# Loads and stores in 256 KB pieces, paced by the matmul engine: a chunked attention block on one Trainium2 core

## The chip, the cores and the metric

The kernel runs on one core of a Trainium2 chip. The metric is the device time of one execution in microseconds (us), and the number compared is the median of several runs.

## The reference

The input is a context of 16 batches x 256 channels x 2048 tokens in float32, and a residual x of the same shape. Queries, keys and values are all projections of the context (256x256 weights and biases); attention with 8 heads of 32 channels works within chunks of 64 tokens; its output is projected again, masked and added to x, and each channel of a batch is normalised over its 2048 tokens:

```python
attn = softmax(einsum('bnqhd,bnkhd->bnhqk', qh, kh) * scale + mask_bias)   # 64 x 64 per chunk and head
out  = einsum('bnhqk,bnkhd->bnqhd', attn, vh) @ W_out.T + b_out
out  = out.transpose(0, 2, 1) * masks + x
return (out - mean(out, axis=2)) * rsqrt(var(out, axis=2) + 1e-5)
```

## The kernel before

The work is one software pipeline, unrolled in full. A step is 128 tokens (two chunks), a unit is 512 tokens (four steps), a batch is four units, so there are 256 steps and 64 units. `all_steps` (L118) calls each engine's own `step` for i from -13 to 277, and `At.item(lag, period, ...)` (L79) says which item a step handles: an item with period 4 comes once a unit, and its lag places it before (negative) or after the step that makes its scores. Every engine runs its own list in program order and waits on semaphores that count finished items.

In step i the matmul engine PE does, in this order: the scores of step i (four mask matmuls L698, then 48 small ones L707, which raise `scored`), the attention output of step i-4 (48 small ones, L730), the transposes of the probabilities of step i-3 (L744), one of the four Q and K projections of the unit that is five steps ahead (six matmuls of 512 columns, L671 through `project`, which raise `qk_proj`), and then, on odd steps, half a unit of V (L789, `v_proj`), on even steps half of an output projection (L671 again, `y_proj`). Each projection is made of three passes over a half-precision pair (high and low part), so DVE, ACT and POOL split every operand in two: ACT takes the high part, DVE or POOL the rest. DVE also does the row maxima and sums (L573, L579, L586), POOL multiplies the probabilities by the inverse sum (L441) and adds x (L401, tile `z_sb`); it waits for x only at the first half of a unit (L399). When a batch's four units are in `z_sb`, DVE aggregates, POOL makes `rstd` and `shift` (L413 to L419), and ACT writes the normalised tiles (L529) into `out_tiles`, which lie over `w_rows` and `w_t`, the space of the weights.

All loads and stores are issued by SP (L346 to L376), which computes nothing. In a step it can issue, in this order: the context of a unit (L331, 512 KB, lag -13), a mask row spread over 128 partitions (L364, 256 KB, lag -4), the x of a unit (L368, 512 KB, lag 7), and a finished output unit (L375, 512 KB; four of them a batch, on even steps). SP waits only for the buffer to be free (`ctx_lo_done`, `y_masked`, `z_done`) and, before a store, for ACT to have written the tile (`out_done`). Nothing else holds it: as soon as a buffer is free and its own earlier entries are through, it issues whatever follows in its list, even if that belongs to later steps. The context and x have two buffers each, the masks five. The context is read by ACT at step lag -8 (L454), the mask by DVE at lag -2 (L638), x by POOL at lag 12.

Of the kernel before, what the change touches and what calls it, by code (L numbers as in the profile page):

```python
# [39 lines left out]
N, C, T = 16, 256, 2048  # L40
HEADS, CHUNK = 8, 64
DH = C // HEADS
G = C // P
# [5 lines left out]
MASKS = 5  # L49
# [74 lines left out]
def build(nc, x, ctx_in, masks, w_in, b_in, w_out, b_out, out):  # L124
    es = ExitStack()
    with es:
# [135 lines left out]
        def ctx_load_of(at):  # L262
            return at.item(-13, 4, UB, UNITS)
# [8 lines left out]
            return at.item(-2, 4, UB, UNITS)  # L272

        def x_load_of(at):
            return at.item(7, 4, UB, UNITS)

        def rstd_of(at):
            return at.item(28, SB, 1, N)
# [40 lines left out]
        @block.sync  # L319
        def _(sp):  # L320
            ctx_v = ctx_in.rearrange("n (g p) t -> n p g t", p=P)
            x_v = x.rearrange("n (g p) t -> n p g t", p=P)
            out_v = out.rearrange("n (g p) t -> n g p t", p=P)

            def tokens(v):
                t0 = v % UB * UNIT
                return slice(t0, t0 + UNIT)

            def load_context(at):
                v = ctx_load_of(at)  # L330
                sp.dma_start(ctx_raw[v % 2][:, :, :], ctx_v[at.b + v // UB, :, :, tokens(v)]) \  # L331
                  .then_inc(ctx_loaded[v % 2], 16)

            for k, m in enumerate(W_ORDER):
                if m == W_OUT:
                    src = w_out.rearrange("(t p) c -> p t c", p=P)
                else:
                    src = w_in.rearrange("(m t p) c -> m p t c", p=P, t=G)[m, :, :, :]
                sp.dma_start(w_rows[:, m * G:(m + 1) * G, :], src).then_inc(w_loaded[k], 16)
                if k == 0:  # L340
                    load_context(At(0, FIRST))
            sp.dma_start(b_in_col[:, :], b_in.rearrange("(t p) -> p t", p=P)).then_inc(b_loaded, 16)
            sp.dma_start(b_out_col[:, :], b_out.rearrange("(t p) -> p t", p=P)).then_inc(b_loaded, 16)
            registers = [sp.alloc_register(f"wait{k}") for k in range(5)]

            def step(at):  # L346
                waits = []
                v_ctx, v_mask, v_x = ctx_load_of(at), mask_load_of(at), x_load_of(at)
                if v_ctx is not None:

                    waits.append((ctx_lo_done, UB * G, (v_ctx - 1) * G, 1))
                if v_mask is not None:

                    waits.append((y_masked, UB * G, (v_mask - MASKS + 1) * G, 1))
                if v_x is not None:

                    waits.append((z_done, UB * G, (v_x - 1) * G, 1))
                wait_all(sp, at, waits, registers)
                if v_ctx is not None and not first_unit(at, v_ctx):
                    load_context(at)  # L360
                if v_mask is not None:
                    v = v_mask
                    row = masks[at.b + v // UB, :, tokens(v)]
                    sp.dma_start(mask[v % MASKS][:, :], row.to_broadcast([P, UNIT])) \  # L364
                      .then_inc(mask_loaded[v % MASKS], 16)
                if v_x is not None:
                    v = v_x
                    sp.dma_start(x_sb[v % 2][:, :, :], x_v[at.b + v // UB, :, :, tokens(v)]) \  # L368
                      .then_inc(x_loaded[v % 2], 16)
                bv = out_of(at, 1)  # L370
                if bv is not None:
                    n, v = bv

                    wait(sp, at, out_done, UB * G, n * UB * G + (v + 1) * G)
                    sp.dma_start(out_v[at.b + n, :, :, tokens(v)].rearrange("g p t -> p g t"), out_tiles[v]) \  # L375
                      .then_inc(stored[v], 16)  # L376

            all_steps(sp, step)

            for s in stored:  # L380
                sp.wait_ge(s, 16 * N + 16)

        @block.gpsimd
        def _(pool):
            pool.memset(ident[:, :], 0.0).then_inc(ident_zeroed, 1)
            for tile, value in ((minus_half, -0.5), (minus_one, -1.0), (eps, EPS)):
                pool.memset(tile[:, :], value).then_inc(consts_ready, 1)
            pool.wait_ge(ident_zeroed, 1)
            pool.affine_select(out=ident[:, :], in_=ident[:, :], compare_op=ALU.not_equal, fill=1.0, base=0,
                               pattern=[[-1, P]], channel_multiplier=1).then_inc(consts_ready, 1)  # L390

            def step(at):
                y = y_of(at, 2)
                if y is not None:
                    v, g = y // G, y % G

                    wait(pool, at, y_masked, UB * G, y + 1)
                    if g == 0:
                        wait(pool, at, x_loaded[v % 2], UB // 2, v // 2 + 1, 16)  # L399
                    wait(pool, at, out_done, UB * G, y - 2 * UB * G + 1)  # L400
                    pool.tensor_tensor(z_sb[v // UB % 2][:, v % UB, g, :], y_sb[:, :], x_sb[v % 2][:, g, :], ALU.add) \  # L401
                        .then_inc(z_done, 1)

                w = v_of(at, 1)
                if w is not None:
                    wait(pool, at, v_hi_done, SB // 2, w + 1)
                    pool.tensor_tensor(v_part(w, LO), v_whole[:, :, :], v_part(w, HI), ALU.subtract).then_inc(v_lo_done, 1)  # L407
                n = rstd_of(at)
                if n is not None:

                    wait(pool, at, aggregated, 1, n + 1)
                    wait(pool, at, out_done, UB * G, n * UB * G)
                    pool.tensor_tensor(var_eps[:, :], mean_var[:, :, 1], eps[:, :], ALU.add).then_inc(rstd_chain, 1)  # L413
                    wait(pool, at, rstd_chain, 1, n + 1)
                    pool.tensor_tensor(rstd[:, :], var_eps[:, :], minus_half[:, :], ALU.pow).then_inc(rstd_done, 1)
                    wait(pool, at, rstd_done, 3, 3 * n + 1)
                    pool.tensor_tensor(shift[:, :], mean_var[:, :, 0], rstd[:, :], ALU.mult).then_inc(rstd_done, 1)
                    wait(pool, at, rstd_done, 3, 3 * n + 2)
                    pool.tensor_tensor(shift[:, :], shift[:, :], minus_one[:, :], ALU.mult).then_inc(rstd_done, 1)  # L419
                h = o_of(at, 1)  # L420
                if h is not None:
                    v, cols = h // 2, slice(256 * (h % 2), 256 * (h % 2) + 256)

                    wait(pool, at, o_hi_done, SB // 2, h + 1)
                    pool.tensor_tensor(o_lo[v % 2][:, :, cols], o_whole[h % 2][:, :, :],  # L425
                                       o_hi[v % 2][:, :, cols], ALU.subtract).then_inc(o_lo_done, 1)
                v = ctx_split_of(at, 1)
                if v is not None:

                    wait(pool, at, ctx_hi_done, UB, v + 1)  # L430
                    for ci in range(G if v else 1):
                        wait(pool, at, ctx_hi_done, UB, v + 1)
                        pool.tensor_tensor(ctx_lo[v % 2][:, ci, :], ctx_raw[v % 2][:, ci, :],  # L433
                                           ctx_hi[v % 2][:, ci, :], ALU.subtract).then_inc(ctx_lo_done, 1)
                r = scores_of(at, 1)
                if r is not None:

                    wait(pool, at, inv_done, SB, r + 1)
                    p3 = probs[r % 4][:, :].rearrange("p (a k) -> p a k", k=CHUNK)
                    inv = row_inv[r % 4][:, :].unsqueeze(2).to_broadcast([P, 8, CHUNK])  # L440
                    pool.tensor_tensor(p3, p3, inv, ALU.mult).then_inc(normed, 1)  # L441
            all_steps(pool, step)

        @block.scalar
        def _(act):
            for s in stored:
                act.sem_inc(s, 16)

            def split_context(at):
                v = ctx_split_of(at)  # L450

                wait(act, at, ctx_loaded[v % 2], UB // 2, v // 2 + 1, 16)
                wait(act, at, v_proj, SB // 2, 2 * (v - 1))
                nc.scalar.activation(ctx_hi[v % 2][:, :, :], ctx_raw[v % 2][:, :, :], ACT.Copy) \  # L454
                    .then_inc(ctx_hi_done, 1)
# [16 lines left out]
            def step(at):  # L472
# [50 lines left out]
                if bv is not None:  # L523
                    n, v = bv

                    wait(act, at, rstd_done, 3, 3 * n + 3)
                    wait(act, at, stored[v], 1, n + 1, 16)
                    for g in range(G):
                        nc.scalar.activation(out_tiles[v][:, g, :], z_sb[n % 2][:, v, g, :], ACT.Identity,  # L529
                                             bias=shift[:, g:g + 1], scale=rstd[:, g:g + 1]).then_inc(out_done, 1)  # L530
# [301 lines left out]
```

## Time and profile before

| What | us |
|---|---|
| median of three runs (1181.45 to 1190.78) | 1190.73 |
| the profiled execution's own time | 1191.74 |
| its span, first to last instruction | 1189.9 |

The engines are PE (matmul; PEld is its weight load), DVE, ACT, POOL, and SP, whose queue is written SPq. Views of the profile group instructions by source line, list what each engine waited for, and follow the chain of work that ended last. "issue" as the reason of a wait means that the engine waited for nothing that the profile shows: no semaphore, no operand. The DMA view lists three queues: q1 carries what the kernel issues, q8 and q14 carry instructions.

### The profile page before, as it was taken

What the parts mean: (1) busy time and instruction counts of PE and PEld (TensorE: products, weight loads), DVE (VectorE), ACT (ScalarE), POOL (GpSimd) and SP (SyncE); (2) the same over time, 40 slices, a digit from 0 to 9 for tenths busy, and PEclk for the clock granted to TensorE, in tenths of its full rate; (3) what the DMA queues carried; (4) which work ended last, traced back from release to release, by engine and by line L of the source; (5) the groups of instructions that cost most, each with busy time, mean ns of one, the idle gap of its engine ahead of it and who ended that gap; (6) DMA issues with size and microseconds to landing.
All of it is one profiled execution on the core that took longest, in us unless ns stands there. A gap on an engine that the chain in (4) does not pass through costs nothing.

```text
span 1189.9 us, 68067 instructions
## 1 busy us (share of the span) xinstructions
PE 1116.5 (94%) x30488; PEld 741.1 (62%) x30488; DVE 1028.4 (86%) x1906; ACT 852.8 (72%) x1482; POOL 887.2 (75%) x840
## 2 busy tenths in 40 slices
PE   7999999999999989999999899999999989899983
PEld 4666666666666666666666566666666656566651
DVE  4989989998998989889889898888988879888993
ACT  5766776777778677776777767767776767767764
POOL 3777877877787777767778777777768767787773
PEclk9999999999999999999999999999999999999997
DMA  4222142324315324242233223233242332423213
GB/s 125 82 84 92 63 148 91 115 96 128 119 56 162 87 88 127 68 142 92 83 127 109 101 92 125 86 127 105 70 145 82 110 105 70 147 85 105 92 57 143
DMA packets 63875, 122.87 MB, mean 103 GB/s; under 512 B 5216, under 2 KB 6240, under 8 KB 63584
## 3 DMA queue, kind: packets, MB, share of 16 engines
q1 hardware_dynamic: 63584, 118.51, 30.6%
q8 instruction: 241, 3.95, 1.3%
q14 instruction: 50, 0.41, 0.1%
HBM read 84.94 MB, written 33.55 MB: 100 GB/s over the span
## 4 chain that ended last, share of the span: by engine, by line
PE 92%; issue 4%; DVE 1%; ACT 1%; POOL 1%; DMA 0%; ACTq 0%; SPq 0%; DVEq 0%; POOLq 0%
PE ring_bank L671 41%; PE ring_bank L789 14%; PE t_bank L744 13%; PE o_bank L730 10%; PE s_bank L707 8%; PE s_bank L698 5%; DMA w_rows<-in_L_xattn_W_in_dram 0%; POOL z_sb L401 0%; DVE probs L586 0%; ACT w_t L529 0%; DVE row_max L573 0%; DVE y_sb L610 0%; DVE row_sum L579 0%; ACT w_rows L529 0%; DVE q_sb L566 0%
## 5 line engine op out<-in xcount | busy, mean ns | idle before, releaser
L441 POOL TENSOR_TENSOR probs<-probs,row_inv 128x512 f32<-128x512 f32 x256 | 273.6, 1069 | 112.1 <-DVE row_inv L593 111.8
L486 ACT ACTIVATE pt_hi<-t_bank 128x512 f16<-128x512 f32 x256 | 154.0, 601 | 240.9 <-PE t_bank L744 240.8
L573 DVE TENSOR_REDUCE row_max<-s_bank 128x8 f32<-128x512 f32 x256 | 176.0, 687 | 62.3 <-PE s_bank L707 61.5
L407 POOL TENSOR_TENSOR v_sb<-v_whole,v_sb 128x512 f16<-128x512 f32 x128 | 148.2, 1158 | 94.3 <-ACT v_whole L480 94.3
L598 DVE TENSOR_TENSOR pt_lo<-t_bank,pt_hi 128x512 f16<-128x512 f32 x256 | 167.2, 653 | 37.2 <-ACT pt_hi L486 36.9
L433 POOL TENSOR_TENSOR ctx_lo<-ctx_raw,ctx_hi 128x512 f16<-128x512 f32 x127 | 145.4, 1166 | 61.5 <-ACT ctx_hi L454 61.5
L401 POOL TENSOR_TENSOR z_sb<-y_sb,x_sb 128x512 f32<-128x512 f32 x128 | 162.8, 1272 | 19.9 <-DVE y_sb L610 19.9
L586 DVE TENSOR_TENSOR probs<-s_bank,row_max 128x512 f32<-128x512 f32 x256 | 174.4, 681 | 0.0
L579 DVE TENSOR_REDUCE row_sum<-probs 128x8 f32<-128x512 f32 x256 | 173.1, 676 | 0.0
L744 PE MATMUL t_bank<-ident,probs 128*128 128x128 f32 x1024 | 168.8, 288 | 4.1 <-issue 3.8
L518 ACT ACTIVATE probs<-probs 128x512 f32<-128x512 f32 x256 | 162.7, 636 | 2.7 <-DVE probs L586 2.7
L730 PE MATMUL o_bank<-pt_hi,v_sb 64*32 64x64 f16 x8192 | 134.0, 194 | 27.8 <-issue 24.1
L707 PE MATMUL s_bank<-k_sb,q_sb 32*64 32x64 f16 x12288 | 145.4, 191 | 12.2 <-issue 12.0
L671 PE MATMUL ring_bank<-ctx_hi,w_lo 128*128 128x512 f16 x512 | 153.6, 382 | 0.6 <-issue 0.6
L425 POOL TENSOR_TENSOR o_lo<-o_whole,o_hi 128x512 f16<-128x512 f32 x128 | 154.2, 1205 | 0.0
L671 PE MATMUL ring_bank<-ctx_hi,w_hi 128*128 128x512 f16 x512 | 153.6, 382 | 0.1
L671 PE MATMUL ring_bank<-ctx_lo,w_hi 128*128 128x512 f16 x512 | 153.2, 381 | 0.0
L707 PEld LDWEIGHTS s_bank<-k_sb,q_sb 32*64 32x64 f16 x12288 | 141.7, 106 | 13.9 <-issue 13.8
L730 PE MATMUL o_bank<-pt_lo,v_sb 64*32 64x64 f16 x4096 | 124.8, 192 | 1.6 <-issue 1.3
L566 DVE SCALAR_TENSOR_TENSOR k_sb<-ring_bank,b_in_col,k_sb 128x512 f16<-128x512 f32 x128 | 94.4, 737 | 34.8 <-ACT k_sb L509 34.4
L509 ACT ACTIVATE k_sb<-ring_bank,b_in_col 128x512 f16<-128x512 f32 x128 | 88.9, 694 | 45.7 <-PE ring_bank L671 45.4
L730 PEld LDWEIGHTS o_bank<-pt_hi,v_sb 64*32 64x32 f16 x8192 | 92.4, 90 | 43.1 <-issue 28.7
(62 smaller groups left out, 2185.7 us busy)
## 6 DMA issues: line engine op xcount, KB each, us to landing
ctx_raw<-in_ctx_dram SPq DMA_DIRECT2D x64, 512.0 KB, 4.9
x_sb<-in_x_dram SPq DMA_DIRECT2D x64, 512.0 KB, 5.7
mask<-in_mask_Bx1x_ff_dram SPq DMA_DIRECT2D x64, 256.0 KB, 5.7
out_dram<-w_rows SPq DMA_DIRECT2D x32, 512.0 KB, 3.1
out_dram<-w_t SPq DMA_DIRECT2D x32, 512.0 KB, 3.2
w_rows<-in_L_xattn_W_in_dram SPq DMA_DIRECT2D x3, 256.0 KB, 5.5
w_rows<-in_L_xattn_W_out_dram SPq DMA_DIRECT2D x1, 256.0 KB, 6.2
b_in_col<-in_L_xattn_b_in_dram SPq DMA_DIRECT2D x1, 3.0 KB, 5.1
```

What stands on the lines that cost most here:

```text
L401: pool.tensor_tensor(z_sb[v // UB % 2][:, v % UB, g, :], y_sb[:, :], x_sb[v % 2][:, g, :], ALU.add) \
L441: pool.tensor_tensor(p3, p3, inv, ALU.mult).then_inc(normed, 1)
L518: nc.scalar.activation(probs[r % 4][:, :], probs[r % 4][:, :], ACT.Exp, scale=1.0 / Q_GAIN).then_inc(exp_done, 1)
L573: dve.tensor_reduce(by_row(row_max[r % 2]), s_rows(), AX.X, ALU.max).then_inc(max_done, 1)
L579: dve.tensor_reduce(row_sum[r % 2][:, :], p3, AX.X, ALU.add).then_inc(sum_done, 1)
L586: dve.tensor_tensor(p4, s_rows(), by_row(row_max[r % 2]).unsqueeze(3).to_broadcast([P, 2, 4, CHUNK]), ALU.subtract).then_inc(shifted, 1)
L598: dve.tensor_tensor(pt_lo[r % 2][:, :], t_bank[:, :], pt_hi[r % 2][:, :], ALU.subtract) \
L671: ins = nc.tensor.matmul(dst, w[:, w_block(matrix, co, ci), :], a[:, ci, :], start=k == 0 and ci == 0, stop=k == 2 and ci == G - 1)
L707: ins = nc.tensor.matmul(dst[:, g, c, :], q_sb[v % 2][rows, g, a, chunk], k_sb[v % 2][rows, g, b, chunk], start=False, stop=k == 2, skip_g ...
L730: ins = nc.tensor.matmul(o_tile(c, g, r % 2)[head, :], v_sb[w % VS][rows, r % 2, part, P * g + head.start:P * g + head.stop], pt[r % 2][ro ...
L744: ins = nc.tensor.transpose(t_bank[:, k * P:(k + 1) * P], probs[r % 4][:, k * P:(k + 1) * P], ident[:, :])
L789: ins = nc.tensor.matmul(dst.rearrange("p (a c) -> p a c", a=G), c[v % 2][:, ci, t0:t0 + P], wv, start=k == 0 and ci == 0, stop=k == 2 and ...
```

## The change

The context and x loads are each cut into two DMAs of 256 KB (one per group g of 128 channels), and so are the stores; the mask is 256 KB already. In a step SP now has three places. Before the first it waits until PE has finished the scores of this step, before the second until PE has finished this step's Q or K projection, and after the second until it has finished V or the output projection. At the first place go the context's first half, the mask and x's first half; at the second the second halves of context and x and the store's first half; at the third the store's second half. x is loaded at lag 9 instead of 7, so in another step than the context. Semaphores that count DMAs go up by 32 a tile where they went up by 16, the first of two stores waits only for its own half of the tile, and the registers of the combined waits are gone.

```diff
--- before.py
+++ after.py
@@ -272,7 +272,7 @@
             return at.item(-2, 4, UB, UNITS)
 
         def x_load_of(at):
-            return at.item(7, 4, UB, UNITS)
+            return at.item(9, 4, UB, UNITS)
 
         def rstd_of(at):
             return at.item(28, SB, 1, N)
@@ -326,9 +326,9 @@
                 t0 = v % UB * UNIT
                 return slice(t0, t0 + UNIT)
 
-            def load_context(at):
+            def load_context(at, g):
                 v = ctx_load_of(at)
-                sp.dma_start(ctx_raw[v % 2][:, :, :], ctx_v[at.b + v // UB, :, :, tokens(v)]) \
+                sp.dma_start(ctx_raw[v % 2][:, g, :], ctx_v[at.b + v // UB, :, g, tokens(v)]) \
                   .then_inc(ctx_loaded[v % 2], 16)
 
             for k, m in enumerate(W_ORDER):
@@ -338,47 +338,67 @@
                     src = w_in.rearrange("(m t p) c -> m p t c", p=P, t=G)[m, :, :, :]
                 sp.dma_start(w_rows[:, m * G:(m + 1) * G, :], src).then_inc(w_loaded[k], 16)
                 if k == 0:
-                    load_context(At(0, FIRST))
+                    for g in range(G):
+                        load_context(At(0, FIRST), g)
             sp.dma_start(b_in_col[:, :], b_in.rearrange("(t p) -> p t", p=P)).then_inc(b_loaded, 16)
             sp.dma_start(b_out_col[:, :], b_out.rearrange("(t p) -> p t", p=P)).then_inc(b_loaded, 16)
-            registers = [sp.alloc_register(f"wait{k}") for k in range(5)]
 
             def step(at):
-                waits = []
-                v_ctx, v_mask, v_x = ctx_load_of(at), mask_load_of(at), x_load_of(at)
+                v_ctx, v_mask, v_x, bv = ctx_load_of(at), mask_load_of(at), x_load_of(at), out_of(at, 1)
+                if v_ctx is not None and first_unit(at, v_ctx):
+                    v_ctx = None
+                r, j = scores_of(at), qk_of(at)
+                w, y = v_of(at), y_of(at)
+
+                def store(g):
+                    n, v = bv
+                    wait(sp, at, out_done, UB * G, n * UB * G + v * G + g + 1)
+                    sp.dma_start(out_v[at.b + n, :, :, tokens(v)].rearrange("g p t -> p g t")[:, g, :],
+                                 out_tiles[v][:, g, :]).then_inc(stored[v], 16)
+
+                if r is not None:
+
+                    wait(sp, at, scored, SB, r + 1)
                 if v_ctx is not None:
 
-                    waits.append((ctx_lo_done, UB * G, (v_ctx - 1) * G, 1))
-                if v_mask is not None:
-
-                    waits.append((y_masked, UB * G, (v_mask - MASKS + 1) * G, 1))
-                if v_x is not None:
-
-                    waits.append((z_done, UB * G, (v_x - 1) * G, 1))
-                wait_all(sp, at, waits, registers)
-                if v_ctx is not None and not first_unit(at, v_ctx):
-                    load_context(at)
+                    wait(sp, at, ctx_lo_done, UB * G, (v_ctx - 1) * G)
+                    load_context(at, 0)
                 if v_mask is not None:
                     v = v_mask
                     row = masks[at.b + v // UB, :, tokens(v)]
+
+                    wait(sp, at, y_masked, UB * G, (v - MASKS + 1) * G)
                     sp.dma_start(mask[v % MASKS][:, :], row.to_broadcast([P, UNIT])) \
                       .then_inc(mask_loaded[v % MASKS], 16)
                 if v_x is not None:
                     v = v_x
-                    sp.dma_start(x_sb[v % 2][:, :, :], x_v[at.b + v // UB, :, :, tokens(v)]) \
+
+                    wait(sp, at, z_done, UB * G, (v - 1) * G)
+                    sp.dma_start(x_sb[v % 2][:, 0, :], x_v[at.b + v // UB, :, 0, tokens(v)]) \
                       .then_inc(x_loaded[v % 2], 16)
-                bv = out_of(at, 1)
+                if j is not None:
+
+                    wait(sp, at, qk_proj, SB, j + 1)
+                if v_ctx is not None:
+                    load_context(at, 1)
+                if v_x is not None:
+                    v = v_x
+                    sp.dma_start(x_sb[v % 2][:, 1, :], x_v[at.b + v // UB, :, 1, tokens(v)]) \
+                      .then_inc(x_loaded[v % 2], 16)
                 if bv is not None:
-                    n, v = bv
-
-                    wait(sp, at, out_done, UB * G, n * UB * G + (v + 1) * G)
-                    sp.dma_start(out_v[at.b + n, :, :, tokens(v)].rearrange("g p t -> p g t"), out_tiles[v]) \
-                      .then_inc(stored[v], 16)
+                    store(0)
+                if w is not None:
+
+                    wait(sp, at, v_proj, SB // 2, w + 1)
+                elif y is not None:
+                    wait(sp, at, y_proj, UB * G, y + 1)
+                if bv is not None:
+                    store(1)
 
             all_steps(sp, step)
 
             for s in stored:
-                sp.wait_ge(s, 16 * N + 16)
+                sp.wait_ge(s, 32 * N + 32)
 
         @block.gpsimd
         def _(pool):
@@ -396,7 +416,7 @@
 
                     wait(pool, at, y_masked, UB * G, y + 1)
                     if g == 0:
-                        wait(pool, at, x_loaded[v % 2], UB // 2, v // 2 + 1, 16)
+                        wait(pool, at, x_loaded[v % 2], UB // 2, v // 2 + 1, 32)
                     wait(pool, at, out_done, UB * G, y - 2 * UB * G + 1)
                     pool.tensor_tensor(z_sb[v // UB % 2][:, v % UB, g, :], y_sb[:, :], x_sb[v % 2][:, g, :], ALU.add) \
                         .then_inc(z_done, 1)
@@ -444,12 +464,12 @@
         @block.scalar
         def _(act):
             for s in stored:
-                act.sem_inc(s, 16)
+                act.sem_inc(s, 32)
 
             def split_context(at):
                 v = ctx_split_of(at)
 
-                wait(act, at, ctx_loaded[v % 2], UB // 2, v // 2 + 1, 16)
+                wait(act, at, ctx_loaded[v % 2], UB // 2, v // 2 + 1, 32)
                 wait(act, at, v_proj, SB // 2, 2 * (v - 1))
                 nc.scalar.activation(ctx_hi[v % 2][:, :, :], ctx_raw[v % 2][:, :, :], ACT.Copy) \
                     .then_inc(ctx_hi_done, 1)
@@ -524,7 +544,7 @@
                     n, v = bv
 
                     wait(act, at, rstd_done, 3, 3 * n + 3)
-                    wait(act, at, stored[v], 1, n + 1, 16)
+                    wait(act, at, stored[v], 1, n + 1, 32)
                     for g in range(G):
                         nc.scalar.activation(out_tiles[v][:, g, :], z_sb[n % 2][:, v, g, :], ACT.Identity,
                                              bias=shift[:, g:g + 1], scale=rstd[:, g:g + 1]).then_inc(out_done, 1)
```

## Rows read from the trace of the kernel before

**Rows 1.** The page's first part, PE: busy us, share, count.
```profile
PE 1116.5 (94%) x30488; PEld 741.1 (62%) x30488; DVE 1028.4 (86%) x1906; ACT 852.8 (72%) x1482; POOL 887.2 (75%) x840
```

**Rows 2.** Waits of PE, 60 to 1140: waited for, us, times, longest.
```profile
PE o_bank L730 <- issue: 25.1, 20, 3.3
PE s_bank L707 <- issue: 11.8, 16, 2.1
PE t_bank L744 <- issue: 3.8, 2, 2.1
```

**Rows 3.** Everything of L698 (mask matmuls): duration ns, first and last start.
```profile
L698 PE MATMUL s_bank<-masked,neg_w x1024: 292/292/293, 21.8 to 1154.3; 32*64 32x256 bf16 x171
```

**Rows 4.** Chain that ended last, a clean stretch: start, us, what.
```profile
1067.67 2.59 PE ring_bank L671 x12
...
1070.49 0.39 PE s_bank L707 x48
...
1071.94 1.29 PE ring_bank L671 x6
1073.24 1.31 PE ring_bank L789 x12
...
1076.23 2.59 PE ring_bank L671 x12
```

**Rows 5.** Engines by window, a whole clean batch: busy, clock, DMA share, GB/s.
```profile
221.00:289.40 68.40, 67.59 (x1897) 45.08 (x1895) 62.81 (x117) 52.34 (x92) 54.47 (x52) 1.00 0.33 106
```

**Rows 6.** The same chain, its idle pieces around 964 and 1020 to 1040.
```profile
964.05 3.33 issue
...
1019.89 1.24 issue
...
1025.68 0.33 issue
...
1039.27 1.61 issue
```

**Rows 7.** Engines by window, after the longest stall (PEclk is third last).
```profile
967.00:970.40 3.40, 3.02 (x33) 1.76 (x33) 0.69 (x1) 0.60 (x1) 2.01 (x2) 0.50 0.03 10
```

**Rows 8.** SP's issues, 1020 to 1034: start, us to issue, line, DMA.
```profile
1020.91 0.38 SPq L375 DMA_DIRECT2D out_dram<-w_rows  x1
1031.42 0.38 SPq L375 DMA_DIRECT2D out_dram<-w_t  x1
1031.90 1.21 SPq L331 DMA_DIRECT2D ctx_raw<-in_ctx_dram  x1
1033.16 0.51 SPq L368 DMA_DIRECT2D x_sb<-in_x_dram  x1
1033.71 0.47 SPq L364 DMA_DIRECT2D mask<-in_mask_Bx1x_ff_dram  x1
```

**Rows 9.** DMA queues in 1032.6 to 1038.3: every queue that moved.
```profile
q1 hardware_dynamic: 862, 1.66, 93.8%
```

**Rows 10.** The same in 1038.3 to 1039.5, q8's row.
```profile
q8 instruction: 1, 0.02, 5.1%
```

**Rows 11.** Page, the instruction queue over the whole span: packets, MB, share.
```profile
q8 instruction: 241, 3.95, 1.3%
```

**Rows 12.** DMAs of L375 (store), then L368 (x): issue to landing.
```profile
DMA to landing us min/median/max: 2.7/3.1/4.4
...
DMA to landing us min/median/max: 3.9/5.7/7.8
```

**Rows 13.** Timeline: PE's Q/K projection of step 249, POOL's first reading of x of unit 60.
```profile
1135.01 0.59 PE L671 MATMUL ring_bank<-ctx_lo,w_hi 128*128 128x512 f16 x2
...
1145.16 1.27 POOL L401 TENSOR_TENSOR z_sb<-y_sb,x_sb 128x512 f32<-128x512 f32 x1 [0.17 <-DVE y_sb L610]
```

**Rows 14.** Timeline of the end: SP's last store of batch 14, POOL on unit 63.
```profile
1171.82 0.37 SPq L375 DMA_DIRECT2D out_dram<-w_t  x1
...
1174.55 1.26 POOL L401 TENSOR_TENSOR z_sb<-y_sb,x_sb 128x512 f32<-128x512 f32 x1 [1.33 <-DVE y_sb L610]
```

## The prediction

> **What bounds the kernel now.** I read the busy shares first. PE is at work for 1116.5 of 1189.9 us [rows 1], and no other engine is as near to the whole span: DVE has 1028.4, POOL 887.2. So a gain must come out of PE's idle time, or out of stretches where PE runs slowly. Next the waits of PE, from 60 to 1140 us so that start and end stay out. Every one over a rounding error has "issue" as its reason: 25.1 + 11.8 + 3.8 = 40.7 us, in 38 stops of up to 3.3 us [rows 2]. PE waits for no engine here, for no buffer and for no load.
>
> The same number comes out of the pace. The first mask matmul starts at 21.8 and the last at 1154.3 [rows 3], which is 255 steps in 1132.5 us. In a clean stretch the projections of two steps later start 1076.23 - 1067.67 = 8.56 us later [rows 4], so 4.28 us a step. A whole batch can run so: a window of 16 steps, 68.4 us, has PE busy for 67.59, while 106 GB/s move as in the mean batch [rows 5]; DVE has 62.81 in it and POOL 54.47, so both keep up. 255 x 4.28 = 1091.4, and 1132.5 - 1091.4 = 41.1 us of excess. That is the sum of the stops (40.7), give or take rounding, and a little that the clock took: after the longest stop (3.33 us at 964.05 [rows 6]) the granted clock was 0.50, the 1.2 GHz level, for 3.4 us [rows 7].
>
> What does PE wait for? Take the stop of 1.61 us at 1039.27 [rows 6]. Ahead of it SP issued store, context, x and mask between 1031.42 and 1034.2 [rows 8]: 1792 KB at once. From 1032.6 to 1038.3 the kernel's own queue q1 is at 93.8%, and no other queue has moved anything [rows 9]. In the next 1.2 us queue q8 moves one packet of some 16 KB [rows 10]; PE goes on at 1039.27 + 1.61 = 1040.88, some 1.5 us later. Over the whole run q8 moves 241 packets [rows 11], and PE and PEld have 30488 instructions each [rows 1]: 3.95 MB over 60976 is 65 bytes apiece, 253 instructions a packet. So q8 brings PE's instructions in blocks of about one step's length (1132/241 = 4.7 us apart), and PE stands still when one that fell due in a burst of data comes only after it. The stops are those of instruction supply.
>
> The Trainium skill speaks against this reading. "Runtime: NRT & Kernel Launch", Instruction fetch mechanics, has the instructions refilled in 16 KiB blocks by a queue of their own, and calls the cost of crossing a block "mostly hidden"; "DMA: Bandwidth & Descriptors", Queues, rings and completion order, has each DMA engine take turns between its queues packet by packet, so that a block would not have to sit out a burst. By the two the gain would be nothing (rival 1). The block size agrees with this trace (3.95 MB in 241); the taking of turns does not: no q8 packet in 5.7 us of burst, one right behind it [rows 9, 10].
>
> **The change part by part.**
>
> *Pieces and pacing.* A piece holds the DMA engines for: at the rate of the burst, 1.66 MB in 5.7 us or 291 GB/s [rows 9], 0.26 MB takes 0.9 us. The places in a step are PE's scores, projection, and V or output projection; the clean step ends them at 1070.88, 1073.23 and 1074.55 [rows 4], and the next scores end 4.28 after the first, so they lie 2.4, 1.3 and 0.6 us apart, and no place gets more than one piece, since context and x come on odd steps (lag -13, lag 9), mask and stores on even ones. The longest row of pieces is mask, store, store within one step, the last two perhaps touching: 1.8 us. The burst of [rows 8] held its block for over 5.7 us and cost 1.61, so up to about 4 us would have cost nothing by that stop alone. But a block that comes late makes the next one tight: after the stop of 1.24 us at 1019.89, the second one of 0.33 us at 1025.68 followed one store of 512 KB only, issued at 1020.91 [rows 6, 8]. So a delay of 1.5 us is not always free; one of 0.9 us mostly is. For what is left of the 41.1 us the bounds are 0 (no piece ever costs) and 21 us (each of 64 units has one stop like the small one, 0.33 us). I take 5 us, near the lower end, as PE is idle for only 0.8 us in a whole batch with all its bursts [rows 5]. Gain: 41.1 - 5 = 36.1 us, clock included, as it fell behind stops only.
>
> *More issues on SP.* Seven pieces a unit of 17.1 us instead of four DMAs at 0.4 to 0.5 us each [rows 8] make 3.5 us. SP has nothing else to do; free, between 0 and 0.
>
> *New waits on SP.* Queued behind them are only its own later DMAs. The context has five steps from its load to ACT (21 us), the mask two to DVE (8 us) against landings of 3.9 to 7.8 us for 512 KB in a burst [rows 12]. Hidden. With the pacing gone as cover, the price would be an ACT or DVE wait in every unit.
>
> *x two steps later.* This is the tight one. Unit 60's second piece will go out when the projection of step 249 ends, 1135.01 + 0.59 = 1135.6; POOL reads x at 1145.16 [rows 13]: 9.56 us, and a 512 KB load landed in 5.7 us, at worst 7.8 [rows 12]. Hidden in steady state, by 1.8 us even in the worst row. At the end it is not. With no scores and no projections left, PE's last steps are short. x of unit 63 now stands behind the store of step 260, whose second half goes out at 1171.82 [rows 14], so its pieces go at about 1172.2 and 1172.7. A load lands after 3.9 us at the least for 512 KB [rows 12]; I take 3.5 for a half, so 1176.2, where POOL read it at 1174.55 [rows 14]. That is 1.7 us late (0 to 5, by landings from under 1.9 to 6.5), and all of it shows, as the batch's statistics, scales and last stores follow.
>
> *The last stores* gain by halves: the first goes out when half its tile is done, and the last has 256 KB to move, 0.7 us less at the rate above (0 to 0.9).
>
> *The start.* One more issue of 0.4 to 0.5 us ahead of the second weight matrix; the transfers there wait for each other anyway. 0 to 0.5, I take 0.
>
> Sum on the profiled execution: 1191.74 - 36.1 + 1.7 - 0.7 = 1156.6 us. The median of the runs stands 1.0 us below that execution, so I forecast 1156. (One of the three runs was at 1181.45, so the stops vary by some 9 us between executions; with fewer of them this should shrink.)
>
> **The rivals.**
>
> 1. *The stops are not the transfers' doing, or a block's delay does not come from the length of a burst.* For it: "issue" names no cause, and there are 38 stops [rows 2] in 64 units that all have a burst. This is what the pages above would make of it. Against it: [rows 9, 10], and the stops always some 1.5 us behind a late block. Time: 1191 to 1193, the 1.7 us of the end included.
>
> 2. *Half a cure.* The blocks are tight even without a burst, and 448 pieces meet 241 blocks far more often than 64 bursts did. If each unit loses 0.33 us, 21 us are left: 1191.74 - 41.1 + 21 + 1 = 1172.
>
> 3. *Slower: pieces make every block late.* The place is PE, at each block's end; the price is the small stop of 0.33 us [rows 6], now at each of 241 blocks, as a piece goes out in nearly every place and a block never gets back its lead: 80 us, so 1191.7 - 41.1 + 80 = 1230. It decides from 41.1/241 = 0.17 us a block on. Against it: pieces take 0.9 us of every 2.4, so more than half of the blocks meet none.
>
> **How the numbers follow.** Forecast (up to 1166) 0.70, half a cure (1166 to 1179) 0.14, no effect (1179 to 1203) 0.09, slower 0.07. This kernel's measurement tells a change of about 1% (12 us) from none. Faster by over 1%: 0.70 + 0.14 = 0.84; same 0.09; slower 0.07. The range goes from 1191.74 - 41.1 - 0.7 - 1 = 1148.5, all stops gone and x in time, up to 1177, which takes in most of rival 2; about 0.18 is left out.
>
> **What would show it.** The profile after should have: PE's "issue" waits between 60 and 1140 us at 5 us or so instead of 40.7, none over 1 us; first to last mask matmul in about 1096 us instead of 1132.5; q8 still 241 packets, and no 6 us without one; DMA traffic spread, with the same bytes; no 0.50 in the clock in the middle; POOL waiting for x_sb once, near the end, for 1 to 2 us. Wrong in the cause: issue waits still near 40 us with single pieces around them. Wrong in the cover: POOL's L401 or ACT's L454 waiting for DMAs all along. DVE would be next in line at 62.8 of 68.4 us a batch; if waits for L586 or L598 appear on PE, the pace of 4.28 us was not only PE's own.

## The result, and the profile after

The median went from 1190.76 to 1144.78 us (four runs each), a ratio of 0.9628 with a 95% interval of 0.9569 to 0.9688: 46 us less, where 35 were forecast, and below the low end of the range (1148.5). The profiled execution took 1147.79 us, with a span of 1145.8.

The page's first part of the changed kernel, against [rows 1]: PE's busy time is 9 us less, its idle time 35 us less (73.4 to 38.2).

```profile
PE 1107.6 (97%) x30488; PEld 739.2 (65%) x30488; DVE 1029.1 (90%) x1906; ACT 850.7 (74%) x1482; POOL 885.1 (77%) x840
```

The waits of PE in it, from 60 to 1110 us (waited for, us, times, longest), against [rows 2]:

```profile
PE s_bank L718 <- DVE probs L606: 1.6, 2, 0.9
PE o_bank L750 <- issue: 1.3, 3, 0.6
PE s_bank L727 <- issue: 0.7, 1, 0.7
PE t_bank L764 <- issue: 0.6, 1, 0.6
```

The stops of 40.7 us are down to 2.6 (the DVE wait comes after 1090 us, in the last steps, which have no Q or K projection). The instruction queue moves what it did:

```profile
q8 instruction: 240, 3.93, 1.4%
```

Read packet by packet between 70 and 1090 us, q8's 16 KB blocks started over 6.5 us apart 34 times in the kernel before, and never in this one (6.3 at most).

The place of the stops in the instruction stream ties them to these blocks. The trace has 61688 instructions of PE: 30488 matmuls, 30488 weight loads, and 712 that only its sequencer handles, which the prediction left out when it found 253 to a packet. They fill 241 blocks of 256, as many as q8 moved packets. Numbered from 0 in each block of 256, all 39 "issue" stops of the kernel before between 60 and 1110 us end at instruction 193, 194 or 195 of a block, and so do the 5 of the changed kernel and those of every other run below, 203 stops in 13 profiles. Each of the 39 ended 2.2 to 3.0 us after q8 had started on a block.

A window over 16 steps of the changed kernel, against [rows 5] (span, then busy PE, PEld, DVE, ACT, POOL, granted clock, DMA share, GB/s): PE has no idle time at all, with more data moving.

```profile
450.00:518.45 68.45, 68.45 (x1905) 45.89 (x1904) 63.84 (x119) 52.61 (x94) 55.20 (x53) 1.00 0.36 111
```

SP's issues of one stretch (start, us with what lies between if there are two, DMA), against [rows 8]. Here the halves of a store, of the context, a mask, the next store and the halves of x are spread over 13 us.

```profile
440.38 1.50 SPq L356 DMA_DIRECT2D out_dram<-w_t  x2
442.19 2.67 SPq L331 DMA_DIRECT2D ctx_raw<-in_ctx_dram  x2
446.51 0.33 SPq L371 DMA_DIRECT2D mask<-in_mask_Bx1x_ff_dram  x1
448.81 1.67 SPq L356 DMA_DIRECT2D out_dram<-w_t  x2
450.75 0.34 SPq L377 DMA_DIRECT2D x_sb<-in_x_dram  x1
453.08 0.34 SPq L386 DMA_DIRECT2D x_sb<-in_x_dram  x1
```

The end: POOL on x of unit 63 (L421, first half, second half), and DVE's `y_sb` before it (L630), against [rows 14]. DVE was done at 1128.1, POOL began at 1131.28: 3.1 to 3.2 us late, waiting for a load whose second piece was issued at 1126.36 and so landed some 4.9 us after its issue.

```profile
1126.36 0.45 SPq L386 DMA_DIRECT2D x_sb<-in_x_dram  x1
...
1127.34 0.75 DVE L630 SCALAR_TENSOR_TENSOR y_sb<-ring_bank,y_bias,mask 128x512 f32<-128x512 f32 x1 [1.38 <-PE ring_bank L691]
...
1131.28 1.26 POOL L421 TENSOR_TENSOR z_sb<-y_sb,x_sb 128x512 f32<-128x512 f32 x1 [4.44 <-issue]
```

**Where the time went.** The first mask matmul (L698 before, L718 after) of a step is a good mile post. These are the timelines of PE at step 12 and step 248, before and then after:

```profile
66.84 0.30 PE L698 MATMUL s_bank<-masked,neg_w 32*64 32x256 bf16 x4
...
1128.29 0.30 PE L698 MATMUL s_bank<-masked,neg_w 32*64 32x256 bf16 x4
```

```profile
67.81 0.30 PE L718 MATMUL s_bank<-masked,neg_w 32*64 32x256 bf16 x4
...
1082.19 0.30 PE L718 MATMUL s_bank<-masked,neg_w 32*64 32x256 bf16 x4
```

| Stretch | before, us | after, us | difference |
|---|---|---|---|
| start to step 12 | 66.84 | 67.81 | +0.97 |
| step 12 to 248 | 1061.45 | 1014.38 | -47.07 |
| step 248 to the end | 61.6 | 63.6 | +2.0 |
| span | 1189.9 | 1145.8 | -44.1 |

A second profile of the changed kernel has 1012.4 us for steps 12 to 248, so two executions of it differ there by 2 us.

### The profile page after: what moved, and what is told of

Its sections match the earlier page's. It is cut to its first block, busy times and chain, and to the rows that moved or that the text cites. A ratio compares the mean times of both kernels' runs of the same rounds, so it can differ in the third digit from the quotient of the medians.

```text
span 1145.8 us, 68643 instructions
## 1 busy us (share of the span) xinstructions
PE 1107.6 (97%) x30488; PEld 739.2 (65%) x30488; DVE 1029.1 (90%) x1906; ACT 850.7 (74%) x1482; POOL 885.1 (77%) x840
## 4 chain that ended last, share of the span: by engine, by line
PE 95%; issue 1%; ACT 1%; DVE 1%; DMA 1%; POOL 0%; SPq 0%; ACTq 0%; DVEq 0%; POOLq 0%
PE ring_bank L691 43%; PE ring_bank L809 14%; PE t_bank L764 13%; PE o_bank L750 11%; PE s_bank L727 9%; PE s_bank L718 5%; DMA w_rows<-in_L_xattn_W_in_dram 0%; ACT w_t L549 0%; DVE probs L606 0%; POOL z_sb L421 0%; ACT w_rows L549 0%; DVE row_max L593 0%; ACT o_hi L517 0%; DVE row_sum L599 0%; DVE q_sb L586 0%
## 5 line engine op out<-in xcount | busy, mean ns | idle before, releaser
L421 POOL TENSOR_TENSOR z_sb<-y_sb,x_sb 128x512 f32<-128x512 f32 x128 | 163.0, 1273 | 21.3 <-DVE y_sb L630 16.9
L453 POOL TENSOR_TENSOR ctx_lo<-ctx_raw,ctx_hi 128x512 f16<-128x512 f32 x127 | 145.4, 1166 | 31.6 <-ACT ctx_hi L474 31.5
L727 PE MATMUL s_bank<-k_sb,q_sb 32*64 32x64 f16 x12288 | 142.1, 191 | 1.8 <-issue 1.8
L764 PEld LDWEIGHTS t_bank<-ident,probs 128*128 128x128 f32 x1024 | 107.4, 141 | 12.2 <-issue 0.8
```

What stands on the lines that cost most here:

```text
L727: ins = nc.tensor.matmul(dst[:, g, c, :], q_sb[v % 2][rows, g, a, chunk], k_sb[v % 2][rows, g, b, chunk], start=False, stop=k == 2, skip_g ...
L764: ins = nc.tensor.transpose(t_bank[:, k * P:(k + 1) * P], probs[r % 4][:, k * P:(k + 1) * P], ident[:, :])
```

## The experiments

Theory A is that of the prediction: PE stands still when its next block of instructions comes behind a queue of data. Each expectation is quoted as it was written before its run.

**Pieces only** (the three waits on PE are out, x at lag 7):

```diff
-                    wait(sp, at, scored, SB, r + 1)
...
-                    wait(sp, at, qk_proj, SB, j + 1)
...
-                    wait(sp, at, v_proj, SB // 2, w + 1)
-                elif y is not None:
-                    wait(sp, at, y_proj, UB * G, y + 1)
...
-            return at.item(9, 4, UB, UNITS)
+            return at.item(7, 4, UB, UNITS)
```

> The change with its three waits for PE taken out and x back at lag 7: the DMAs are cut into 256 KB pieces, but go out as soon as buffers allow, one behind the other. Theory A (an instruction block waits for as long as data is queued without a gap, whatever the size of the DMAs): bursts stay at 1280 to 1792 KB, so PE's issue waits between 60 and 1140 us stay at 30 to 50 us and the time at 1180 to 1198. Theory B (a block can slip in between two DMAs, so small DMAs alone cure it): issue waits under 10 us, time 1143 to 1155.

Measured: 1166.01 us, ratio 0.9765 (0.9724 to 0.9806). Neither theory's number: issue waits were 18.1 us, half way.

```profile
PE o_bank L748 <- issue: 12.0, 16, 1.8
PE s_bank L725 <- issue: 3.6, 6, 0.8
PE t_bank L762 <- issue: 1.9, 2, 1.2
PE ring_bank L689 <- issue: 0.6, 2, 0.4
```

So a cut in two helps by itself, by a good half of the whole gain, and isn't enough. The "whatever the size of the DMAs" of theory A is refuted.

**x at lag 9 only** (the kernel before, one number changed):

```diff
-            return at.item(7, 4, UB, UNITS)
+            return at.item(9, 4, UB, UNITS)
```

> The kernel before with x at lag 9 and nothing else: whole 512 KB DMAs, not held to PE. Theory A: x leaves the burst of context and mask, the longest burst falls from 1792 to 1280 KB (5 us) and most are 512 to 768 KB, so the issue waits fall to 5 to 20 us and the time to 1152 to 1170. Theory C (pacing by PE is what matters): little changes, 1180 to 1195.

Measured: 1172.28 us, ratio 0.98 (0.975 to 0.985), issue waits 20.1 us; 2.3 us above the range given for theory A and 7.7 below that for C, with the waits at the top of theory A's. Taking 512 KB out of the largest bursts is worth 21 us with nothing cut or paced.

**Pieces and x at lag 9, unpaced** (the first three edits above without the last):

> The changed kernel without its three waits for PE: pieces of 256 KB and x at lag 9, unpaced. Pieces alone gave 0.9765 of before and x at lag 9 alone 0.98. If the two parts add up, 0.956, as much as the whole change (0.963), so that pacing would be idle: 1138 to 1148. If a burst of several DMAs back to back still makes blocks late (up to 1280 KB, 5 us), 1152 to 1166, and pacing is worth the rest.

Measured: 1164.96 us, ratio 0.9758 (0.9705 to 0.981), issue waits 12.6 us. The two parts don't add: together they give what pieces alone give. The waits of SP for PE carry the rest, 0.976 to 0.963.

**Paced, whole DMAs.** SP waits for PE at the same places and x is at lag 9, but loads and stores are 512 KB. The lines added to the kernel before:

```diff
+                if scores_of(at) is not None:
+                    wait(sp, at, scored, SB, scores_of(at) + 1)
...
+                if qk_of(at) is not None:
+                    wait(sp, at, qk_proj, SB, qk_of(at) + 1)
...
+                if v_of(at) is not None:
+                    wait(sp, at, v_proj, SB // 2, v_of(at) + 1)
+                elif y_of(at) is not None:
+                    wait(sp, at, y_proj, UB * G, y_of(at) + 1)
```

> SP is held to PE at the same three places and x is at lag 9, but context, x and store are whole DMAs of 512 KB. Theory A: no burst is longer than 512 KB of load (about 3 us with what touches it), so issue waits are 2 to 12 us and the time 1143 to 1156. Theory D (256 KB is what keeps the blocks in time): issue waits of 20 us or more, time over 1165.

Measured: 1147.58 us, ratio 0.9608 (0.9571 to 0.9645), issue waits 3.3 us. Within 3 us of the changed kernel, with every DMA whole. Theory D falls: once SP is held back, 512 KB is small enough, and the cut into pieces adds nothing that these runs can tell.

**Paced pieces, x at lag 7** (the changed kernel with that one number as before):

> The changed kernel with x back at lag 7, so context and x pieces go out at the same places of the same step (512 KB at each). If the place of x matters beside the pacing, PE's issue waits between 60 and 1110 us rise from 2 to over 8 us and the time is over 1150; if pacing alone is enough, issue waits of 2 to 8 us, and the 3.8 us of the end that lag 7 gives back make it 1141 to 1148.

Measured: 1148.29 us, ratio 0.9611 (0.9571 to 0.9652), issue waits 3.3 us. The place of x makes no difference to the total once pieces are paced. Inside it two small ones cancel: this profile has 1016.8 us for steps 12 to 248, 2.4 to 4.4 more than the two of the changed kernel, and 60.4 us after step 248, 3.2 to 3.8 less, as x of the last unit is in time. The median lies 0.3 us above the range, its ratio (on a chip where the kernel before took 1196.91) beside those of the others. This run also mends the theory. With context and x side by side, data flows without a gap from 425.0 to 433.1 us, 8.1 us, longer than the burst of [rows 8]; yet q8 got in twice. Its DMA queues in two windows within that stretch:

```profile
q1 hardware_dynamic: 411, 0.75, 71.2%
q8 instruction: 1, 0.02, 3.5%
...
q1 hardware_dynamic: 375, 0.68, 66.9%
q8 instruction: 1, 0.02, 2.5%
```

The windows are 424.9 to 428 and 428 to 431. SP's issues explain it:

```profile
422.96 1.51 SPq L356 DMA_DIRECT2D out_dram<-w_rows  x2
424.77 0.34 SPq L331 DMA_DIRECT2D ctx_raw<-in_ctx_dram  x1
425.17 0.46 SPq L377 DMA_DIRECT2D x_sb<-in_x_dram  x1
427.17 0.33 SPq L331 DMA_DIRECT2D ctx_raw<-in_ctx_dram  x1
427.55 0.43 SPq L386 DMA_DIRECT2D x_sb<-in_x_dram  x1
429.17 0.33 SPq L371 DMA_DIRECT2D mask<-in_mask_Bx1x_ff_dram  x1
```

No more than three pieces of 256 KB go out within 2 us, and then SP waits; in [rows 8] it is 1792 KB within 3 us. The single case isn't alone. Between 70 and 1090 us, data flows for over 7 us without a pause of 0.05 us 34 times in this run, with 59 blocks started inside these stretches (0.3 us at either end left out); in the kernel before there are 11 such stretches, with 10 blocks. So it isn't how long data flows that makes a block late. What separates the runs is how much has been issued and not yet moved; the table behind the thin kernel has that for each. The depth of the queue was never varied with all else held.

**A longer burst, and the same bytes paced.** Both load x of every unit once more, 512 KB into a tile nobody reads: behind the first x in the kernel before, or in two pieces at free places of the changed kernel.

```diff
+                    wait(sp, at, extra_loaded, UB, v, 16)
+                    sp.dma_start(extra[:, :, :], x_v[at.b + v // UB, :, :, tokens(v)]).then_inc(extra_loaded, 16)
```

```diff
+                more = at.item(10, 4, UB, UNITS)
+                if more is not None:
+                    wait(sp, at, extra_loaded, UB, more, 32)
+                    sp.dma_start(extra[:, 0, :], x_v[at.b + more // UB, :, 0, tokens(more)]).then_inc(extra_loaded, 16)
...
+                more = at.item(11, 4, UB, UNITS)
+                if more is not None:
+                    sp.dma_start(extra[:, 1, :], x_v[at.b + more // UB, :, 1, tokens(more)]).then_inc(extra_loaded, 16)
```

> The kernel before, which also loads x of each unit a second time, 512 KB, into a tile that nobody reads, right behind the first: each burst is 512 KB (1.8 to 2 us) longer. Theory A (PE loses what a burst holds the instruction block beyond its lead): with nearly every unit over the threshold, 64 units lose up to 1.9 us more each, so the issue waits go from 41 us to 110 to 160 and the time to 1260 to 1320. Theory E (PE's stops have to do with where in the step SP issues, or with semaphores, not with how long the queue is full): within 10 us of the kernel before.

> The changed kernel with the same extra 512 KB a unit, in two pieces of 256 KB at places of the step that are free (first place at lag 10, third place at lag 11). Theory A: 2 to 12 us above the changed kernel, 1146 to 1157, as no burst grows by more than a piece. Theory F (the number of bytes that compete with instruction blocks counts, not their grouping): the loss is as large as in the kernel with the longer burst, 1200 or more.

Measured on one chip, where the kernel before took 1190.03 us: 1251.35 (ratio 1.0548, 1.0499 to 1.0597) for the longer burst, 1160.07 (0.975, 0.9704 to 0.9795) for the paced one. The waits of PE in the first, 60 to 1185 us:

```profile
PE o_bank L735 <- issue: 35.2, 20, 2.8
PE s_bank L712 <- issue: 19.1, 15, 2.1
PE ring_bank L676 <- issue: 4.7, 3, 2.4
PE t_bank L749 <- issue: 4.2, 3, 1.8
```

Both are less clean than forecast. The burst cost 61 us, not the 70 to 130 expected, and the listed waits rose only from 41 to 63 us, not to 110. That profile is of the fastest of four executions (1235.52 to 1260.96), and its steps 12 to 248 took 1100.9 us, 39 more than in the kernel before: 22 are listed waits, and 12 stretches of 3.4 us at clock 0.50 instead of two took some 17 more, at 1.7 each (worked out below). The paced bytes cost 14 us, 3 us above the range, in runs that spread from 1152.82 to 1165.42; that profile too is of the fastest, so where the 14 us went isn't shown. But the contrast holds: the same 34 MB cost 61 us in a lump and 14 us in pieces, and E and F are out.

**Thin traffic.** The kernel before, in its own order, but with 16 partitions instead of 128 in each load and store after the first into a buffer:

```diff
-                sp.dma_start(ctx_raw[v % 2][:, :, :], ctx_v[at.b + v // UB, :, :, tokens(v)]) \
+                h = P if v < 2 else 16
+                sp.dma_start(ctx_raw[v % 2][:h, :, :], ctx_v[at.b + v // UB, :h, :, tokens(v)]) \
...
```

> The kernel before with its order of issue, but after the first loads into each buffer only 16 of the 128 partitions are loaded and stored, so an eighth of the bytes goes out at the same moments (the rest of the output isn't written, and later units compute on old data). It tells how long PE's program takes when no block is ever late. If the stops cost what the waits list (41 us), about 1150; if each stop costs 0.2 us more than its listed idle and the clock's falls come on top (52 us in steps 12 to 248 of the kernel before), those 236 steps take 1009 to 1011 us and the time is 1134 to 1141.

Measured: 1140.79 us, ratio 0.9544 (0.9499 to 0.959); a single issue wait of 1.1 us between 60 and 1110 us, and none in steps 12 to 248. These begin here at:

```profile
67.47 0.30 PE L701 MATMUL s_bank<-masked,neg_w 32*64 32x256 bf16 x4
...
1078.21 0.30 PE L701 MATMUL s_bank<-masked,neg_w 32*64 32x256 bf16 x4
```

That is 1010.7 us for the 236 steps, in the range of the second reading. So the kernel before lost 1061.45 - 1010.7 = 51 us there to traffic, not 41, and the changed kernel still loses 3.6 (1.7 in its second profile).

**How deep SP's queue gets.** This comes from the traces of the runs above: the data that SP has issued less what q1 has moved, taken at the end of each issue between 70 and 1090 us (a packet counts as moved at its end).

| Run | most data waiting, KB | blocks over 6.5 us apart | "issue" waits of PE, us |
|---|---|---|---|
| changed kernel | 502 | 0 | 2.6 |
| extra bytes, paced | 549 | 0 | 4.8 |
| paced, whole DMAs | 594 | 4 | 3.3 |
| paced pieces, x at lag 7 | 742 | 6 | 3.3 |
| pieces and x at lag 9, unpaced | 890 | 10 | 12.6 |
| x at lag 9 only | 1020 | 15 | 20.1 |
| pieces only | 1080 | 15 | 18.1 |
| kernel before | 1330 | 34 | 41.3 |
| longer burst | 1730 | 48 | 63.2 |

The waits roughly follow the depth, whether it comes down by pacing, by cutting or by moving x. It also gives a likely reason why a cut alone helps: SP takes 0.43 us in the median to issue a piece (`pieces_only`) and 0.48 us for a whole x (the kernel before), so that data enters the queue at little more than half the rate in pieces, while the engines drain it as before. No run changed the rate of issue alone.

**x of the last unit early.** The changed kernel with a single exception, run against the changed kernel on one chip:

```diff
         def x_load_of(at):
-            return at.item(9, 4, UB, UNITS)
+            last = at.item(7, 4, UB, UNITS)
+            if last is not None and at.b * UB + last >= UNITS - 1:
+                return last
+            v = at.item(9, 4, UB, UNITS)
+            return None if v is None or at.b * UB + v >= UNITS - 1 else v
```

> The changed kernel with x of the last unit alone back at lag 7, ahead of the store of step 260. If the 3.1 us by which POOL started late on that unit are all on the path that sets the end, the time falls by 3 us against the changed kernel (1144.8), to about 1142, and POOL has no wait of over 1.5 us for x in the last 30 us. If the end is set by something else within 1 us of it, less than 1 us is gained.

> The changed kernel once more, to stand on the same chip as the other three: 1142 to 1148, issue waits of PE 1 to 5 us between 60 and 1110 us, POOL some 3 us late on x of the last unit.

> The changed kernel with x of the last unit at lag 7, on the chip of the run above. The first run showed POOL no longer waiting for x at the end and a tail (last mask matmul to end) of 36.2 us against 37.5. If that is the whole gain, 1.2 us less than the changed kernel beside it; if the 3.1 us come free on average, 3 us less; under 0.5 us would say that the stores behind it take the gain back.

Measured: 1144.04 us (0.9581, 0.9546 to 0.9617) on one chip; on another, with six runs of each, 1142.51 (0.9612, 0.9585 to 0.9638) beside 1146.28 (0.9638, 0.9612 to 0.9664) for the changed kernel. The intervals overlap, so the gain isn't clear of the noise in the ratios, but four of the six runs of the new one lie below the lowest of the changed kernel, and the difference of 3.8 us is about the lateness that was removed. From step 248 to the end the two profiles of the new one took 62.3 and 61.4 us, the two of the changed kernel 63.6 and 64.2. POOL no longer waits for x there; it waits for DVE (profile of the second run):

```profile
1126.20 1.26 POOL L425 TENSOR_TENSOR z_sb<-y_sb,x_sb 128x512 f32<-128x512 f32 x1 [1.90 <-DVE y_sb L634]
```

## Why the prediction came out as it did

It was wrong in the size of its main term; the mechanism held.

1. *The bound.* Right. PE's only limit in the long middle was the supply of instructions; with an eighth of the traffic no stop is left in steps 12 to 248.

2. *"The same number comes out of the pace".* This is the step that failed: the 41.1 us of excess, the largest term of the sum, should have been 51. The changed kernel shows it at once. Its first to last mask matmul lie 1108.4 - 22.5 = 1085.9 us apart, where 1096 were forecast, and that is less than the 255 x 4.28 = 1091.4 us which the prediction took for the floor.

```profile
L718 PE MATMUL s_bank<-masked,neg_w x1024: 292/292/293, 22.5 to 1108.4; 32*64 32x256 bf16 x171
```

   I took 41.1 us of excess from 255 steps at 4.28 us, saw the 40.7 of the listed stops, and took each for proof of the other. Both were too low, and agreed by chance. The even steps 0 to 8 have no output projection yet and the last five no Q or K projection, 1.3 us of work each: steps 0 to 12 took 45.0 us and not 51.4, steps 248 to 255 26.0 and not 30.0. That hid 10 us. In the steps 12 to 248, where each has its full work, 236 steps at 4.28 us are 1010.1 us, and the kernel before took 1061.45: 51.4 us more. The waits list 40.2 us in 38 stops there (with one of 0.6 that isn't in [rows 2]). This falls short because a stop costs more than its idle. The stop of 2.10 us in this chain of the kernel before is an example: the step between the last two starts took 6.58 us where the one before it took 4.28, so the stop cost 2.3.

```profile
1087.38 0.23 PE s_bank L698 x4
...
1091.66 0.23 PE s_bank L698 x4
...
1092.14 2.10 issue
...
1098.24 0.23 PE s_bank L698 x4
```

   Set against the median even and odd step (4.27 and 4.29 us), the steps with the 36 stops at full clock are longer by the listed idle and another 5.5 us, 0.15 us a stop. The two other stops were followed by a stretch of 3.4 us at clock 0.50, the one of [rows 7] and one near 513 us; the changed kernel has none in these steps. In the one near 513 us the twelve matmuls that take 2.59 us in [rows 4] took 4.28, 1.7 us longer:

```profile
512.71 4.28 PE ring_bank L671 x12
```

   The two steps were longer than their idle explains by 1.7 and 1.5 us, 3.2 in all. I had called that "a little". The 198 steps without a stop add the last 2.6 us in small delays, where those of the thin kernel add 0.9 (against the same medians). 40.2 + 5.5 + 3.2 + 2.6 = 51.5. The low end of the range rested on the same 41.1 (and its terms add up to 1148.9, not 1148.5), so it was no bound.

3. *What is left of it.* Forecast 5 us; measured 4.3 against the clean pace (1014.4 - 1010.1) and 3.6 against the thin kernel, 2.3 and 1.7 in the second profile. The size held, the reasons given for it did not, so part of this is luck. A piece was to hold the engines for 0.9 us; in the gapless stretch of the lag 7 run 1.87 MB took 8.1 us, 230 GB/s and not 291, which makes 1.1. And the longest row of pieces was to be 1.8 us; in the changed kernel data flows for up to 6.7 us without a pause of 0.05, and still no block is late. What keeps blocks in time is less the short row than the short queue.

4. *More issues, new waits on SP.* Right: ACT, DVE and POOL wait for no load in the middle.

5. *x two steps later.* Hidden in the middle, late at the end, as forecast; 3.1 us instead of 1.7, since a half landed 4.9 us after its issue and not 3.5, behind halves of a store. The early load of the last unit seems to give it back (3.8 us in the medians, within their noise).

6. *The last stores.* From the last ACT instruction's end (1186.6 before, 1143.3 after) to the end of the span it took 3.3 us, now 2.5: 0.8 gained, 0.7 forecast.

7. *The start.* Forecast 0. Up to step 12 this profile lost 1.0 us and the second one of the same kernel 0.7; the two of the last-unit variant, whose start is the same, have 66.8 and 65.8 us there against 66.8 before. That is what executions differ by, and no loss is shown.

With the middle at -47.1 in place of -36.1 and the ends at +3.0 in place of +1.0, the sum is 44.1 of span.

**The rivals.** *Not the transfers' doing*: the place of the stops in their blocks shows that they are instruction supply, and the thin kernel, the extra loads and every variant that moved only SP's issues show that the transfers make the blocks late. Of the two pages of the Trainium skill behind it, "Runtime: NRT & Kernel Launch", Instruction fetch mechanics, calls the crossing of a block "mostly hidden"; the measurement decides against it here, since with data queued in lumps the late blocks cost 51 us of 1190. That each DMA engine takes turns between queues packet by packet ("DMA: Bandwidth & Descriptors", Queues, rings and completion order) doesn't describe what [rows 9, 10] show either; the runs say that a block comes the later, the more was issued ahead of it. *Half a cure* is what the pieces alone bring (1166), or x at lag 9 alone (1172). *Every block late*: refuted for the change, where blocks are 6.3 us apart at most, and even with another 512 KB a unit they are 6.5 at most.

## What to carry to other kernels

When PE waits for "issue" in stops of 1 to 3 us, look at what the instruction queue moved just before: a long unrolled program lives on a 16 KB block every 4.7 us, and a queue that issues as soon as buffers are free can starve it. Hold the issuing queue to the consumer's progress, so that no more than one or two transfers are queued at once; the size of a transfer matters less, and the last unit should be let off the leash. To see whether stops are of this kind, count the engine's instructions from its first: stops for a late block all lie at one place modulo the block's 256. And check an excess over a clean pace on a stretch where all steps have the same work: two wrong numbers can agree.

## What the hardware showed that I had not expected

All 203 "issue" stops of PE in these profiles end at the same place of a block of 256 instructions (number 193 to 195, counted from 0), though blocks start 4.7 us apart and a step takes 4.28.

A stop of PE costs 0.15 us more than the idle that is listed for it (36 stops of the kernel before), and some are followed by a lower clock. In steps 12 to 248 the kernel with the longer burst had 12 stretches of 3.4 us at 0.50, the kernel before two, the changed kernel none. Each of the 14 came behind a stop of 1.6 us or more, and cost some 1.7 us; other stops as long were followed by none.

A cut of a 512 KB DMA into two of 256 KB, issued back to back, halved the stops with the same bytes: the queue then held 1080 KB at most where it had held 1330.
